# Sparse graph attention with a residual norm: a tile's own block of keys leaves the weighted sum, and a row's own column is added by VectorE

## What was changed

The tile's own 128 columns are no longer cleared in the adjacency words: only the byte of each row's own column is (an AND with `not_self`). Neighbours within the own block so come into the gathered list, which keeps its 320 places. The scores of the own block are still computed, but only the diagonal is read from them: VectorE adds `beside` (0 on the diagonal, 1e30 elsewhere) and takes the row's least, and adds a bias that says whether the diagonal of adj is set; that one score stands in column 0 of the exponentials. The weighted sum loses the product over the own block and one of four transposes; VectorE adds the row's own values times its exponential in one more operation over 128x256. The 32 loads of the mask of the own block (128 bytes from each of 128 rows) and the 128-wide half of the bias go; the 4096 diagonal bytes of adj are loaded in three DMAs at the place of the first eight mask loads, and VectorE waits for them before the first `decode`.

```diff
+        diag = sb("diag", [P, TILES], U8)
+        self_bias = sb("self_bias", [P, TILES])
...
-            for t in range(ROWS):
-                mask_in(t)
+            flat = adj.rearrange("n m -> (n m)")
+            cut, row = (TILES - 1) * P * (N + 1), N + 1
+            with nc.allow_non_contiguous_dma("diagonal"):
+                sp.dma_start(diag[:, 0:TILES - 1].unsqueeze(2), flat[0:cut].rearrange("(t p m) -> p t m", p=P, m=row)[:, :, 0:1]).then_inc(s("diag"), 16)
+                sp.dma_start(diag[0:P - 1, TILES - 1:TILES], flat[cut:N * N - 1].rearrange("(p m) -> p m", m=row)[:, 0:1]).then_inc(s("diag"), 16)
+            sp.dma_start(diag[P - 1:P, TILES - 1:TILES], adj[N - 1:N, N - 1:N]).then_inc(s("diag"), 16)
             load_pair(4)
...
-                act.wait_ge(s(f"own{t % ROWS}"), 16 * (t // ROWS) + 16)
-                a_.activation(bias[t % 3][:, 0:P], mask_own[t % ROWS][:, :], ACT.Copy, scale=-UNLISTED, bias=UNLISTED).then_inc(s("bias"), 1)
-                a_.activation(bias[t % 3][:, P:KEYS], mask_list[t // G % 2][:, t % G, :], ACT.Copy, scale=-UNLISTED, bias=UNLISTED).then_inc(s("bias"), 1)
+                a_.activation(bias[t % 3][:, :], mask_list[t // G % 2][:, t % G, :], ACT.Copy, scale=-UNLISTED, bias=UNLISTED).then_inc(s("bias"), 1)
...
-                    a_.copy(PT[n % 2][:, :, :], bank[3][:, :].rearrange("p (c q) -> p c q", c=CHUNKS)).then_inc(s("PT"), 1)
+                    a_.copy(PT[n % 2][:, 0:LC, :], bank[3][:, 0:LC * P].rearrange("p (c q) -> p c q", c=LC)).then_inc(s("PT"), 1)
...
                 for j in range(2):
-                    v_.memset(a[:, j, bass.ts(2 * p + j, P // 4)], 0).then_inc(s("zeroed"), 1)
+                    own = a[:, j, bass.ts(2 * p + j, P // 4)]
+                    v_.tensor_tensor(own, own, not_self[:, :].bitcast(U32), ALU.bitwise_and).then_inc(s("zeroed"), 1)
...
-                v_.tensor_tensor_reduce(out=Et[:, 0:KEYS], in0=bank[2][:, 0:KEYS], in1=bias[t % 3][:, 0:KEYS], scale=1.0, scalar=3.0e38,
+                v_.tensor_tensor_reduce(out=self_s[:, :], in0=bank[2][:, 0:P], in1=beside[:, :], scale=1.0, scalar=3.0e38,
+                                        op0=ALU.add, op1=ALU.min, accum_out=mxs[b][:, 0:1]).then_inc(s("selfs"), 1)
+                v_.tensor_tensor_reduce(out=Et[:, 1:1 + LISTED], in0=bank[2][:, P:KEYS], in1=bias[t % 3][:, :], scale=1.0, scalar=3.0e38,
                                         op0=ALU.add, op1=ALU.min, accum_out=mx[b][:, 0:1]).then_inc(s("Sm"), 1)
+                dve.wait_ge(s("selfs"), 3 * t + 1)
+                v_.tensor_tensor(Et[:, 0:1], mxs[b][:, :], self_bias[:, t:t + 1], ALU.add).then_inc(s("selfs"), 1)
                 dve.wait_ge(s("Sm"), t + 1)
                 dve.wait_ge(s("E"), t + 1)
-                v_.scalar_tensor_tensor(negm_all[:, t, :], mx[b][:, :], Et[:, GE:GE + 1], Et[:, GE + 1:GE + 2], ALU.min, ALU.min).then_inc(s("negm"), 1)
+                v_.scalar_tensor_tensor(neg1[b][:, :], mx[b][:, :], Et[:, GE:GE + 1], Et[:, GE + 1:GE + 2], ALU.min, ALU.min).then_inc(s("selfs"), 1)
+                dve.wait_ge(s("selfs"), 3 * t + 3)
+                v_.tensor_tensor(negm_all[:, t, :], neg1[b][:, :], Et[:, 0:1], ALU.min).then_inc(s("negm"), 1)
...
                 v_.scalar_tensor_tensor(acc[:, b, :], Et[:, EV:EV + D], Et[:, GE + 1:GE + 2], bank[4][:, 0:D], ALU.mult, ALU.add).then_inc(s("acc"), 1)
                 dve.wait_ge(s("acc"), t + 1)
+                v_.scalar_tensor_tensor(acc3[:, :], held[:, t, :], Et[:, 0:1], acc[:, b, :], ALU.mult, ALU.add).then_inc(s("acc3"), 1)
+                dve.wait_ge(s("acc3"), t + 1)
                 dve.wait_ge(s("rden"), t + 1)
                 dve.wait_ge(s(f"m{q}"), 16 * (t // ROWS) + 16)
-                v_.scalar_tensor_tensor(acc2[b][:, :], acc[:, b, :], rden[b][:, :], m_row[q][:, :], ALU.mult, ALU.max).then_inc(s("masked"), 1)
+                v_.scalar_tensor_tensor(acc2[b][:, :], acc3[:, :], rden[b][:, :], m_row[q][:, :], ALU.mult, ALU.max).then_inc(s("masked"), 1)
...
             for p in range(4):
                 pack(p)
+            dve.wait_ge(s("diag"), 48)
+            v_.tensor_scalar(self_bias[:, :], diag[:, :], -UNLISTED, UNLISTED, ALU.mult, ALU.add).then_inc(s("not_self"), 1)
             dve.wait_ge(s("const"), 7)
             decode(0)
...
-                    for c in range(CHUNKS):
-                        k = P if c < CHUNKS - 1 else CONSTS + 3
-                        last = t_.transpose(bank[3][0:k, c * P:(c + 1) * P], SE[n % 3][:, c * P:c * P + k], ident[:, :])
+                    for c in range(LC):
+                        k = P if c < LC - 1 else CONSTS + 3
+                        last = t_.transpose(bank[3][0:k, c * P:(c + 1) * P], SE[n % 3][:, 1 + c * P:1 + c * P + k], ident[:, :])
...
-                    t_.matmul(bank[4][:, 0:D], PT[n % 2][:, 0, :], held[:, n, :], start=True, stop=False)
                     for c in range(LC):
                         v = vals01[:, r, c, D:2 * D] if c < 2 else vals2[:, r, D:2 * D]
-                        last = t_.matmul(bank[4][:, 0:D], PT[n % 2][:, c + 1, :], v, start=False, stop=(c == LC - 1))
+                        last = t_.matmul(bank[4][:, 0:D], PT[n % 2][:, c, :], v, start=(c == 0), stop=(c == LC - 1))
```

More of the change, by code:

```diff
@@ L39 @@
 KEYS = P + LISTED
-GE = KEYS
-DEN = KEYS + 2
-EV = KEYS + 3
+GE = 1 + LISTED
+DEN = GE + 2
+EV = DEN + 1
 WIDE = EV + D
@@ L81, in build @@
         m_row = [sb(f"m_row{i}", [P, D]) for i in range(ROWS)]
-        mask_own = [sb(f"mask_own{i}", [P, P], U8) for i in range(ROWS)]
+        diag = sb("diag", [P, TILES], U8)
+        self_bias = sb("self_bias", [P, TILES])
+        beside = sb("beside", [P, P])
+        not_self = sb("not_self", [P, P], U8)
+        self_s = sb("self_s", [P, P])
+        mxs = [sb(f"mxs{i}", [P, 1]) for i in range(2)]
+        neg1 = [sb(f"neg1{i}", [P, 1]) for i in range(2)]
+        acc3 = sb("acc3", [P, D])
         adj_area = sb("adj_area", [P, 2, 2, N], U8)
@@ L141, in build @@
         PT = [sb(f"PT{i}", [P, CHUNKS, P]) for i in range(2)]
-        bias = [sb(f"bias{i}", [P, KEYS]) for i in range(3)]
+        bias = [sb(f"bias{i}", [P, LISTED]) for i in range(3)]
         TT = [sb(f"TT{i}", [P, H * P]) for i in range(3)]
@@ L226, in masked_in @@
                 sp.dma_start(m_row[t % ROWS][:, :], masked_x[bass.ts(t, P), :]).then_inc(s(f"m{t % ROWS}"), 16)
[L228 to L231, removed]
             def own_in(t):
@@ L269, in _ @@
                     masked_in(n + 6)
-                if tile(n + 8):
-                    mask_in(n + 8)
                 if n in (2, 4, 6, 7):
@@ L288, in _ @@
             g_.memset(pick[:, :], 0.0).then_inc(s("gconst"), 1)
-            pool.wait_ge(s("gconst"), 3)
+            g_.memset(beside[:, :], UNLISTED).then_inc(s("gconst"), 1)
+            pool.wait_ge(s("gconst"), 4)
             g_.affine_select(out=ident[:, :], in_=ident[:, :], compare_op=ALU.not_equal, fill=1.0,
@@ L297, in _ @@
                              base=CONSTS, pattern=[[-1, CONSTS + 3]], channel_multiplier=1).then_inc(s("gconst"), 1)
-            pool.wait_ge(s("gconst"), 4)
+            pool.wait_ge(s("gconst"), 5)
+            g_.affine_select(out=beside[:, :], in_=beside[:, :], compare_op=ALU.not_equal, fill=0.0,
+                             base=0, pattern=[[-1, P]], channel_multiplier=1).then_inc(s("beside"), 1)
             g_.affine_select(out=pick[:, CONSTS:CONSTS + 2], in_=pick[:, CONSTS:CONSTS + 2], compare_op=ALU.not_equal, fill=-1.0,
@@ L604, in masks @@
                 if g >= 2:
-                    dve.wait_ge(s("bias"), 2 * G * (g - 1))
+                    dve.wait_ge(s("bias"), G * (g - 1))
                 v_.tensor_tensor(mask_list[g % 2][:, :, :], near, place_row[:, :].unsqueeze(1).broadcast_to([P, G, LISTED]),
@@ L637, in scores @@
                 b, Et = t % 2, SE[t % 3]
-                dve.wait_ge(s("bias"), 2 * t + 2)
+                dve.wait_ge(s("bias"), t + 1)
                 dve.wait_ge(s("Sp"), t + 1)
@@ L695, in inverse_deviation @@
                 v_.tensor_scalar(shift[b][:, :], r, mv[b][:, 0:1], 1.0 / 8192.0, ALU.mult, ALU.mult).then_inc(s("newton"), 1)
+            dve.wait_ge(s("beside"), 1)
+            v_.tensor_scalar(not_self[:, :], beside[:, :], 1.0, None, ALU.min).then_inc(s("not_self"), 1)
+            dve.wait_ge(s("not_self"), 1)
             for p in range(4):
                 pack(p)
+            dve.wait_ge(s("diag"), 48)
+            v_.tensor_scalar(self_bias[:, :], diag[:, :], -UNLISTED, UNLISTED, ALU.mult, ALU.add).then_inc(s("not_self"), 1)
             dve.wait_ge(s("const"), 7)
```

## What the kernel has to compute

```python
# x, masked_x: 4096 x 256; adj: 4096 x 4096 bool, its diagonal always set,
# each other entry set with probability 0.000488 (about 2 per row)
scale = 1 / 16
x_bar = mean(x, axis=0)
lQ = masked_x @ Wlq;  lK = x @ Wlk;  lV = x @ Wlv + blv
gQ = masked_x @ Wgq;  gK = x_bar @ Wgk;  gV = x_bar @ Wgv + bgv
es = masked_x @ Wes;  eV = masked_x @ Wev + bev
local = where(adj, lQ @ lK.T * scale, -1e9)
glob = gQ @ gK.T * scale
m = max(rowmax(local), glob, es)
le, ge, ee = exp(local - m), exp(glob - m), exp(es - m)
denom = rowsum(le) + ge + ee
res = le / denom @ lV + ge / denom * gV + ee / denom * eV
out = layernorm(x + maximum(res, masked_x))
```

## The kernel as it stood

| | us |
|---|---|
| median of three runs | 318.01 (317.43 to 318.35) |
| the profiled execution | 319.47 |
| its span | 317.7 |
| PE busy | 271.6 (85%) |
| DVE busy | 209.9 (66%) |
| ACT busy | 155.6 (49%) |
| POOL busy | 154.1 (48%) |

### Profiler output for the unedited kernel

How to read it: one execution, slowest core, us unless ns; L and a number is a source line. 1 busy time by engine, 2 the same in 40 slices (tenths; PEclk the granted TensorE clock), 3 DMA queues, 4 the chain that set the end, 5 groups by cost and what they waited for, 6 DMA issues and landing times. The chain is left out here.

```text
span 317.7 us, 5688 instructions
## 1 busy us (share of the span) xinstructions
PE 271.6 (85%) x1628; PEld 233.6 (74%) x1628; DVE 209.9 (66%) x704; ACT 155.6 (49%) x417; POOL 154.1 (48%) x211
## 2 busy tenths in 40 slices
PE   2179999948239999999999999789999999999950
PEld 1168899736138878888788888677888888888840
DVE  0568703682987878688984788889976445344574
ACT  3043655243122456566563655455646665666530
POOL 6000000087713367786574687565756756675110
PEclk9997999986956999999997999999999999999996
DMA  7999999983771395879763559854645754654001
GB/s 262 370 373 378 373 365 378 346 249 92 251 239 53 92 286 171 281 195 304 251 182 99 167 147 272 286 148 129 171 133 154 207 162 150 184 152 132 33 17 34
DMA packets 44421, 65.65 MB, mean 207 GB/s; under 512 B 8804, under 2 KB 35175, under 8 KB 44391
## 3 DMA queue, kind: packets, MB, share of 16 engines
q1 hardware_dynamic: 31104, 38.28, 36.3%
q0 software_dynamic: 6752, 20.98, 22.8%
q10 hardware_dynamic: 6534, 6.03, 5.6%
HBM read 56.89 MB, written 12.58 MB: 219 GB/s over the span
## 5 line engine op out<-in xcount | busy, mean ns | idle before, releaser
L320 POOL DMA_INDIRECT vals<-table,idx_all x90 | 98.4, 1093 | 60.5 <-PE bank L943 33.6
L943 PE MATMUL bank<-vals,PT 128*128 128x256 f32 x192 | 49.3, 395 | 0.0
L943 PEld LDWEIGHTS bank<-vals,PT 128*128 128x128 f32 x192 | 38.1, 198 | 5.6
L643 DVE CUSTOM_DVE_ANT_0 SE<-bank,bias 128x448 f32<-128x448 f32 x32 | 20.0, 624 | 30.1 <-PE bank L900 21.7
L900 PE MATMUL bank<-xTl,TT 128*128 128x320 f32 x128 | 39.8, 433 | 0.0
L914 PE MATMUL bank<-ident,vals 128*128 128x128 f32 x192 | 27.7, 283 | 13.5 <-DMA vals<-table,idx_all 9.6
L914 PEld LDWEIGHTS bank<-ident,vals 128*128 128x128 f32 x192 | 23.6, 146 | 21.0 <-DMA vals<-table,idx_all 11.7
L483 ACT COPY xTl<-bank 128x320 f32<-128x320 f32 x64 | 24.3, 427 | 28.9 <-PE bank L914 28.9
L798 PEld LDWEIGHTS bank<-mT,A 128*128 128x128 f32 x256 | 34.9, 198 | 3.4 <-ACT mT L399 1.5
L341 POOL DMA_INDIRECT vals<-in_x,idx_all x6 | 8.0, 1333 | 59.0 <-issue 59.0
L798 PE MATMUL bank<-mT,A 128*128 128x128 f32 x256 | 34.9, 281 | 1.3 <-ACT mT L399 1.3
(11 more groups left out here) (134 smaller groups left out, 481.6 us busy)
## 6 DMA issues: line engine op xcount, KB each, us to landing
adj_area<-in_adj SPq DMA_DIRECT2D x14, 1024.0 KB, 8.7
m_row<-in_L_gnn_masked_x SPq DMA_DIRECT2D x32, 128.0 KB, 4.3
table<-held ACTq DMA_DIRECT2D x16, 256.0 KB, 6.7
table<-in_x SPq DMA_DIRECT2D x4, 1024.0 KB, 12.8
x_own<-in_x SPq DMA_DIRECT2D x32, 128.0 KB, 2.9
out_rows<-o_t SPq DMA_DIRECT2D x32, 128.0 KB, 1.7
held<-in_x SPq DMA_DIRECT2D x2, 1024.0 KB, 14.9
vals<-in_adj SPq DMA_DIRECT2D x2, 1024.0 KB, 15.8
```

The lines of the kernel that those rows point to most:

```text
L320: g_.indirect_dma_start(out=into, out_offset=None, in_=table, in_offset=bass.IndirectOffsetOnAxis(ap=idx_all[0:FILL[c], t, c:c + 1], axis= ...
L643: v_.tensor_tensor_reduce(out=Et[:, 0:KEYS], in0=bank[2][:, 0:KEYS], in1=bias[t % 3][:, 0:KEYS], scale=1.0, scalar=3.0e38, op0=ALU.add, op ...
L943: last = t_.matmul(bank[4][:, 0:D], PT[n % 2][:, c + 1, :], v, start=False, stop=(c == LC - 1))
```

## A guess before measuring

Prediction: TensorE limits the late loop steps, VectorE those with list work, DMA the first stage. From 318 us: -6 late, +14 list, -1.5 light, +2 filling and draining, +9 first stage, giving 335.5 us, between 323 and 352.

## Measured

Slower: a run takes 2.3% more time than it did.

The changed kernel takes 324.68 us (median of four runs, 323.68 to 325.08) against 318.06 us (four runs of the kernel before): 6.6 us more, a ratio of 1.023 with a 95% interval of 1.0182 to 1.0278. The forecast was 335.5 us.

What follows compares the result with a forecast made beforehand.

Steps and rivals of the forecast that it cites:

- late steps: Main loop after step 20, TensorE busy without a break: a step falls from 6.34 to about 5.8 us, eleven give back 6 us.
- first stage: Bound by DMA, before the loop: 4,096 single diagonal bytes delay adjacency and table loads, partly absorbed; +9 us, the least certain term.
- list steps: Loop steps with list work, VectorE never idle: about 1.15 us more per step, some 14 steps pay nearly whole, +14 us.
- light steps: The few loop steps without list work: each gains half a microsecond, -1.5 us together.
- Filling and draining: Start and end of the main loop, where VectorE's chain is exposed: about +2 us.

## Afterwards

### Why the direction was right and the size nearly three times too large

**The main cause.** VectorE limits the loop steps in which it also makes lists, and the change gives it more to do there than TensorE's relief in the late steps is worth. Four kernels show it. With TensorE's cut alone, the own column left out, the kernel took 312.4 us; with VectorE's work alone and all of TensorE's, 325.6; with both, 324.7; with neither, 318. VectorE's work so costs 7.5 us over a full TensorE, and 12.3 over a relieved one (15 by the two quicker executions of the first kernel). By stretch, tiles 0 to 18 took 131.92 us in the loop of before in its own profile and 128.35 in a quicker execution of it with 64 semaphore increments (instructions that only count up and change nothing else) behind the loop, 124.80 with TensorE's cut alone, 139.62 with VectorE's work alone and 137.48 with both. Tiles 18 to 31 took 76.75 and 76.76, 71.88, 77.12 and 71.24. The loop's loss and gain nearly cancel, though: of the 6.6 us about 3.4 are a branch at the end of the program, and 1 to 4.5 are the first stage. Two terms of the forecast failed in their size, the 12.5 us of the list steps with the light ones (measured 5.6 to 9.1) and the 9 us of the first stage, and the branch was not in it.

**The late steps: right.** The prediction took 0.54 us off each step after the last list, because TensorE is busy without a break there: 6.34 to 5.8 us, together 6 us. Measured: 5.79 us a step, and 5.5 us over tiles 18 to 31. (One profile of the changed kernel, with 48 increments behind the loop, lost 1.7 us of that in a single step; why is open.)

**The list steps: right mechanism, the size too large.** The prediction charged 1.15 us to a step with list work, and 14 us in all, with 1.5 given back by the light steps. A step with a pack rose by 0.92 us, from 7.62 to 8.54. The rows split it: the added pass over 128x256 takes 0.52 from start to start, as foreseen. The scores with their one-column operations rose from 0.85 to 1.10 us, by 0.25 and not by 0.65: one of the two new one-column operations starts at 209.48, in the 0.12 us between the read of the minimum and the operation that needs it, which stood empty before. Clearing one byte a row instead of the block adds 0.16 us, which was not counted. The Trainium skill, page "VectorE: DVE Perf Modes", section on the TRN2 errata, says that VectorE's operations with a source in SBUF pay a fixed extra latency per instruction; the trace agrees with a fixed part, as operations on a single column take 0.15 to 0.22 us and one over 256 columns 0.48.

Nor do 14 steps pay it whole: VectorE had idle time that the prediction put at nothing. In the loop of before, in the quicker execution, it waited 5.4 us for score products and 1.8 us for sums between tile 0 and tile 18; in the changed kernel 1.4 us are left of that. These waits took up part of the new work: 8 of the 18 steps rose by 0.8 us or more. The stretch rose by 9.1 us against that execution and by 5.6 against the profile of the kernel before, where the prediction had 12.5 with the light steps counted. The two references are 3.6 us apart. The second had 3.4 us at half clock in this stretch, but the steps at that clock hold only 1.7 of the difference, and the first step, with 1.3, most of the rest. The usual rise probably lies between the two.

**Filling and draining: too large where it can be read.** The prediction added 2 us for the ends of the loop, where VectorE's chain is exposed. The last step rose from 4.57 to 5.10 us, by 0.5, which is inside the figures for tiles 18 to 31. The filling can't be told from the first stage.

**The first stage: right mechanism, the size at least twice too large.** The prediction gave 9 us to the 4,096 single bytes of the diagonal, sized by the 7.97 us for which eight mask loads held the queue. That figure was nearly all backlog ahead of them: the next load of `vals` began at 41.59 us with the masks (42.24 and 42.29 in two more profiles with them) and at 41.08 with neither masks nor diagonal, 0.5 to 1.2 us apart. With the diagonal it began at 46.47 us, so these loads did hold the others back, as the prediction said, by 5.4 us. Between 40 and 48 us the transfers fell from 368 to 188 GB/s. The bytes' own time says less: a packet of one byte takes 9 ns, one of the 128-byte mask packets 13 ns, which is 2.3 us of the 16 engines for all 4,096 bytes and 3.3 us for the 4,096 mask packets that they replace. VectorE did wait 14.86 us for them, but nearly all of it was the idle time that it had in the same chain a few operations later. About 1.4 us were left, by the profiles with and without the loads, and TensorE waited 1.41 us for VectorE there; its clock was then at the lower level from 62 to 70 us, where it was at 0.93 in the changed kernel without the loads. At the first tile's statistics the loads had cost 3.8 us (102.84 against 99.07 us). Without them the kernel took 321.35 us at a ratio to before of 1.0176, where the changed one has 1.023. Against the kernel before, the first stage came 1.0 us later by its own profile and 4.5 by the quicker execution, and not 9.

**The end: not foreseen.** At the end each engine branches over the general path. TensorE's branch took 3.81 us instead of 0.37, and it ends the span. The change took 192 instructions out of TensorE's stream (1,628 products and as many weight loads became 1,532 of each), which moved the branch against the blocks in which instructions are loaded. Sixty-four increments behind the last sum of the kernel before made its branch take 3.71 us and the kernel 1.06% slower (0.51 to 1.61%); 48 in the changed kernel brought it down to 0.49 us, and 192 to 0.36. The Trainium skill, page "Runtime: NRT & Kernel Launch", section "Instruction fetch mechanics", says that instructions are refilled in 16 KiB blocks of 256 and that a taken branch to a block outside the window waits for a DMA. The trace agrees: in the four long branches, and in no short one, 16,384 bytes of instructions are loaded on queue 8, in 1.06 to 1.41 us. What the rest of the 3.4 us goes to is open. About 3.4 us of the 6.6 are this, and have nothing to do with the attention. That the time lay within the forecast's 323 to 352 us was luck: without the 3.4 us it would be 321.3 by the trace.

**The sum.** The profiled executions of the two kernels are 4.3 us apart: 1.0 in the first stage, 5.6 in the list steps, -5.5 late, and 3.3 at the end. The one of before was slower than its median and the one of the change quicker than its own, which makes up the rest to 6.6. From the quicker execution of before the terms are 4.5, 9.1 and -5.5, and with the branch, which that one had too, 3.4: 11.5 us, too much by 5, as that execution was quicker than usual by 2.7 to 4.5 us. How the 6.6 us divide between first stage and list steps stays open within these bounds; the kernel before varies by itself from 313.5 to 318.7 us on one chip. Without the branch the change would have been worth about +3 us, while the forecast had +17.5.

### What to carry to other kernels

Sum a change by stages with different limits: the same work of 0.8 to 0.9 us a step was paid in full where VectorE never waits and was free where it waits 0.96 us for TensorE after it. How long a queue was held is not a transfer's cost, as it has the backlog in it (7.97 us here, where leaving the loads out moved the next one by 0.5 to 1.2); nor are the packets' own times (2.3 us here, where the next load came 5.4 us later). Look at when the transfer behind it begins, and at which engine then waits for the first time. And when a program ends in a branch over code that isn't run, compare the time behind the last computation of both profiles before explaining a difference of a few microseconds by the work.

### What the hardware showed unexpectedly

- A branch that isn't computing anything took 0.36 to 0.49 us or 3.45 to 3.81 us, by the place of the branch in TensorE's stream: short in the kernel before, in it with VectorE's work added, and in the changed one with 48 or 192 instructions more; long in the changed kernel, in it without the own column or the diagonal loads, and in the kernel before with 64 more.
- A semaphore increment on TensorE takes 0.15 us, start to start, so 96 of them take 14.4 us.
- Four thousand single bytes, one from each row of `adj`, brought the core's transfers from 368 down to 188 GB/s between 40 and 48 us, and to 183 to 204 in the three other kernels that load them.
- A DMA packet of one byte took 9 ns, one of 128 bytes 13 ns and one of 1,024 bytes 46 ns (medians on queue 1, which carries the loads of SyncE, in the traces before and after).
